# Cross-attention and feed-forward kernel on eight cores: new transfer order, smaller pieces, new PSUM homes, and 33 matmuls on a zeroed tile

### What does this kernel compute?

```
layer 0   h = layernorm(x);  q = h wq0, k = ctx wk0, v = ctx wv0          (16 heads of 16)
          scores = q k + bias(token distance, head)                       (512 x 64 per head)
          x1 = x + softmax(scores) v wo0
          h1 = layernorm(x1);  logits = h1 router_w + router_b            (8 experts)
          x2 = x1 + gate * (h1 expert_w[best] + expert_b[best])
layer 1   h = layernorm(x2);  attention as above, scaled by 1/4, no bias  -> x3 = x2 + ...
          h3 = layernorm(x3);  ternary weights (rounded w / mean|w| of each row) and a rank-16 side path
          out = x3 + (relu(h3 (Wfc + side))^2) Wproj
```

### What was edited?

Eight things change, with the arithmetic kept.

1. The constants' table of the position bias moves to the front columns; ACT loads only its 32 rows, SP loads the other columns in 128 rows. The context comes first on SP.
2. The three stores of the bias lines move from ACT's queue to SP's, behind the transfers of the expert, projection and value weights. `bst` comes directly behind `bmax`, and before it only `wfc` of the feed-forward weights. The expert weights come in two halves with a semaphore each.
3. `s0/1` is split: `sb/1` is the bias product alone, later on PE. Chunk 0's `va0`, `w0`, `v0`, `d0` now stand ahead of the first piece that reads `bmax`.
4. Pieces are cut smaller: `m` by bank, `z` on ACT by bank, normalisation and `o` by tile, the weight sums in three (`sp`, `sf0`, `sf1`), the rounding by two or one tile, the routing in three on DVE, `ub` in two (`ub`, `ua`), the last product in 4 per tile.
5. DVE's clips `tg`, `tw`, `tx` move from layer 0's experts to layer 1's attention.
6. All five orders are new.
7. All PSUM homes are new.
8. `FILL` puts 33 matmuls of 128x512 bf16 on a zeroed tile ahead of six PE pieces: 10, 8, 6, 3, 3, 3. They write the piece's own bank once it is free, ahead of the piece's own waits.

```diff
+ONEHOT = CONSTS["onehot"][1]
-FILL = {}
+FILL = {("sa", 0): 10, ("ka0", 0): 8, ("x0", 0): 6, ("q0", 0): 3, ("x0", 1): 3, ("m02", 0): 3}
...
-        ls/0 lx/0 lq0/0 lx/1 lc/0 lk0/0 le/0 bm/0 lp/0 lf/0 bt/0 lv0/0 lb/0 lk1/0 lr/0 tf/0 lv1/0 tw/0 tx/0 tg/0
+        lc/0 lo/0 lx/0 ls/0 lk0/0 lx/1 lq0/0 le0/0 le1/0 lp/0 lv0/0 bs/0 lf/0 bm/0 bt/0 lb/0 lk1/0 lr/0 lv1/0 tf/0
...
+            def line_store(c):
+                sp.wait_ge(lines16_ready, 1)
+                sp.dma_start(ld16.rearrange("(a p) h -> p a h", p=JL), lines16[:]).then_inc(lines_stored, 16)
...
-            act.dma_start(con_s[:], con).then_inc(ld_con, 16)
+            act.dma_start(con_s[0:NB, table], con[0:NB, table]).then_inc(ld_table, 16)
...
-                    if biased(l, c):
-                        pe.wait_ge(bst_loaded, 32)
-                        for m in range(KT):
...
+            def score_bias(c):
+                pe.wait_ge(bst_loaded, 32)
+                for m in range(KT):
+                    for r in range(PJ):
+                        pe.matmul(psum("s0", c, r)[:, m * W:m * W + TB], ident, bst[:, :, m * PJ + r],
+                                  start=False, stop=False, skip_group_check=True)
...
-            def outputs_ffn(ii, ms):
+            def outputs_ffn(ii, j):
...
+                    pe.wait_ge(rl_ready[j][c], 1)
+                    for m in range(2 * j, 2 * j + 2):
```

More of the change, by code:

```diff
@@ L375, in load @@
                 return piece
+            def line_store(c):
+                sp.wait_ge(lines16_ready, 1)
+                sp.dma_start(ld16.rearrange("(a p) h -> p a h", p=JL), lines16[:]).then_inc(lines_stored, 16)
+                sp.wait_ge(lines32_ready, 1)
+                for half in range(2):
+                    sp.dma_start(ld32[half].rearrange("(a p) n -> p a n", p=JL), lines32[:, :, half]).then_inc(lines_stored, 16)
             def bias_keys(c):
@@ L661, in rounded_in @@
[L661 to L672 removed]
+                    act.activation(flat(tfn[:])[:, 0:F], wp_s[:, k], ACT.Abs, accum_out=spj[:, k:k + 1]).then_inc(proj_sums_done, 1)
@@ new lines, in proj_sums, with fc_sums, piece, rounded_in @@
+                    act.wait_ge(proj_sums_done, k + 1)
+            def fc_sums(part):
+                def piece(c):
+                    act.wait_ge(ld_fc, 16)
+                    for m in range(4 * part, 4 * part + 4):
+                        act.activation(tfn[:, part], wfc_s[:, m], ACT.Abs, accum_out=sfc[:, m:m + 1]).then_inc(fc_sums_done, 1)
+                        act.wait_ge(fc_sums_done, m + 1)
+                return piece
+            def rounded_in(part):
+                def piece(c):
+                    act.wait_ge(inverses_set, 1)
+                    act.wait_ge(fc_sums_done, FT)
+                    for m in range(2 * part, 2 * part + 2):
+                        act.activation(wfc_s[:, m], wfc_s[:, m], ACT.Identity, scale=sfcr[:, m:m + 1],
+                                       bias=magic[:]).then_inc(fc_rounded, 1)
+                return piece
@@ L1027, in _ @@
                 k0=tables, bl=line_copy, **scales(G_MOE, moe_maxima, moe_after), **scales(G_FFN, lambda: None, ffn_after),
[L1028 to L1031 removed]
+                ka0=keys(0), ka1=keys(1), va0=values(0), va1=values(1), q0=queries, **{f"m{l}{k}": maxima(l, k) for l in range(2) for k in range(I * KT)},
+                d0=inverses(0), d1=inverses(1), r0=attention(0), r1=attention(1), **{f"o{'ab'[ii]}{l}": residual(l, ii) for l in range(2) for ii in range(I)},
+                **{f"n{n}a": statistics(n) for n in range(4)}, **{f"n{n}{'bc'[ii]}": normalised(n, ii) for n in range(4) for ii in range(I)},
+                x1=low_x(1), x3=low_x(3), g=route, oh=choose, gs=gates, b=chosen_bias, **{f"we{ep}": low_experts(ep) for ep in range(4)},
                 e2=experts(2), e3=experts(3), sa=side_in, st=row_scales,
```

267 lines of the change are left out of this document (126 added, 141 removed).

### What did one profiled run look like?

One profiled execution on the slowest core, in us unless ns is written; L12 is line 12 of the kernel. 1 busy time (PEld: TensorE's weight loads), 2 busy tenths in 40 slices (PEclk: granted clock), 3 DMA queues, 4 the chain that ended last, 5 costly groups with the idle time before them and its releaser, 6 DMA issues.

```text
span 136.7 us, 2125 instructions; the slowest of 8 cores (131.7 to 136.7 us)
## 1 busy us (share of the span) xinstructions
PE 100.3 (73%) x726; PEld 65.9 (48%) x726; DVE 82.2 (60%) x203; ACT 66.0 (48%) x147; POOL 44.1 (32%) x65
## 2 busy tenths in 40 slices
PE   0507868720698958999792999789397947999990
PEld 0407545310674645454340345564344835887870
DVE  0149074800008797789999969897804775357782
ACT  3000598533819999685620000345686011799700
POOL 8522600000000020209999440500082030279530
PEclk9999999996589999999999689999999996899999
DMA  3999539998600000000003860003003000000004
GB/s 100 181 278 294 188 94 182 302 234 243 242 2 2 0 5 0 0 0 0 0 5 66 190 128 0 0 5 70 7 8 73 0 0 0 5 0 0 5 0 153
DMA packets 9070, 10.47 MB, mean 77 GB/s; under 512 B 6428, under 2 KB 7364, under 8 KB 8676
## 3 DMA queue, kind: packets, MB, share of 16 engines
q1 hardware_dynamic: 8148, 10.07, 28.5%
q10 hardware_dynamic: 912, 0.26, 0.9%
HBM read 8.48 MB, written 0.55 MB: 66 GB/s over the span
## 4 chain that ended last, share of the span: by engine, by line
PE 29%; DVE 21%; DMA 21%; ACT 18%; issue 4%; SPq 2%; POOL 2%; ACTq 1%; DVEq 0%; POOLq 0%
PE ps L1054 12%; DMA bst<-bias_lines 11%; DMA bias_lines<-lines 7%; ACT prob L585 5%; PE ps L1186 4%; DMA x<-x 3%; PE ps L1371 3%; ACT wfc_s L666 3%; PE ps L1372 3%; DVE tpn L980 2%; DVE x L928 2%; ACT prob L686 2%; PE ps L1111 2%; DVE ewl L808 2%; ACT ewh L613 2%
## 5 line engine op out<-in xcount | busy, mean ns | idle before, releaser
L450 POOL TENSOR_TENSOR rstd<-ve,neghalf 128x2 f32<-128x2 f32 x8 | 5.6, 695 | 56.4 <-DVE ve L827 56.4
L1054 PE MATMUL ps<-ewh,xh 128*128 128x512 f16 x32 | 12.9, 404 | 4.2 <-DVEq L921 2.7
L553 ACT ACTIVATE xT<-ps 128x512 f32<-128x512 f32 x4 | 2.4, 597 | 24.9 <-PE ps L1111 24.9
L1054 PE MATMUL ps<-ewl,xh 128*128 128x512 f16 x32 | 12.8, 401 | 0.0
L1054 PE MATMUL ps<-ewh,xl 128*128 128x512 f16 x32 | 12.7, 398 | 0.0
L859 DVE TENSOR_REDUCE mx<-ps 128x8 bf16<-128x512 f32 x16 | 10.0, 684 | 3.1 <-PE ps L1054 3.1
L517 POOL TENSOR_TENSOR ew_s<-prob 128x512 f32<-128x512 f32 x7 | 8.4, 1212 | 7.0 <-ACT prob L686 6.9
L1186 PE MATMUL ps<-bst,con_s 128*128 128x160 f32 x16 | 5.0, 480 | 7.2 <-DMA bst<-bias_lines 7.2
L585 ACT ACTIVATE prob<-ps 128x512 f32<-128x512 f32 x16 | 8.3, 603 | 3.3 <-PE ps L1199 3.3
L1011 DVE TENSOR_TENSOR rl<-ew_s,rh 128x512 f16<-128x512 f32 x8 | 7.0, 897 | 4.6 <-POOL ew_s L517 4.6
L1111 PE MATMUL ps<-con_s,xn 128*128 128x128 f32 x32 | 6.2, 335 | 3.8 <-DVE xn L834 3.8
(11 more groups left out here) (183 smaller groups left out, 265.1 us busy)
## 6 DMA issues: line engine op xcount, KB each, us to landing
ew_s<-ew SPq DMA_DIRECT2D x1, 2048.0 KB, 13.3
wp_s<-wp SPq DMA_DIRECT2D x1, 1024.0 KB, 7.5
wfc_s<-wfc SPq DMA_DIRECT2D x1, 1024.0 KB, 13.6
wvo_s<-wvo SPq DMA_DIRECT2D x2, 512.0 KB, 10.0
bst<-bias_lines SPq DMA_DIRECT2D x2, 320.0 KB, 13.8
x<-x SPq DMA_DIRECT2D x2, 256.0 KB, 5.8
wkq_s<-wkq SPq DMA_DIRECT2D x1, 512.0 KB, 15.5
out<-x SPq DMA_DIRECT2D x4, 128.0 KB, 1.8
```

The lines of the kernel that those rows point to most:

```text
L1054: last = pe.matmul(dst, lhsT, rhs, start=n == 0, stop=n == len(terms) - 1)
```

### How fast was the old version?

| what | value |
|---|---|
| median of 3 runs (lowest to highest) | 138.46 us (137.94 to 138.52) |
| span of the profiled execution, slowest core | 136.7 us; the other cores 131.7 to 136.0 |
| outside the span (median less span) | 1.8 us |
| busy, of the span | PE 73%, DVE 60%, ACT 48%, POOL 32% |
| transfers | 10.47 MB, all but three small ones on SP's queue |
| chain that ended last | PE 29%, DVE 21%, DMA 21%, ACT 18% |

### Did it help?

Run time went down by 6.2%.

The changed kernel takes 129.56 us (median of 4 runs, 128.84 to 130.51) against 138.2 beside it: 0.938 of the kernel before, 95% interval 0.930 to 0.945, a gain of 8.6 us. It lies inside the range (119 to 131) and 5 us above the forecast of 124.6. The profiled execution is the slowest of the four (130.51 us); its slowest core is core 1, span 128.7, which is 5.9 above the forecast span of 122.8. In some executions the cores of one die run at a lower granted clock and the time is some per cent longer; the ratios are made without those, the medians of the table further down with them.

What follows compares the result with a forecast made beforehand. Bound by the wait for the bias tile (7.2 us of empty PE, then half-clock matmuls), then PE and DVE handing on to each other. -5.6 - 4.9 - 1.4 - 2.0 = -13.9: span 122.8, time 124.6 us, range 119 to 131.

Steps and rivals of the forecast that it cites:

- A: Span's start to the start of chunk 1's exponentials: 35.8 against 41.44, -5.6 us (-3.8 to -6.9).
- C: Expert stage, first expert product to x2's second statistics: 30.7 against 32.1 us, -1.4 (ends -4.5 and +3).
- The late `bst`: Rival at the bias tile's transfer: lands at 33.6 or 36, exponentials at 40, time 129; chance 0.14.
- If the clock rises after some 3 us of that: PE's early fills: clock then full, walk gives 16.7 for the first queries' copy; 18.0 taken, 19.8 if low.
- the fills hold the queries: Rival at PE's start: clock low until 14, queries' copy at 19.8, time 126.5, or 128 with DVE's wait; chance 0.08.
- 2.5 to 5.0 us of bias product ... so I expect full: PE's bias product before chunk 1's exponentials: full clock expected; `bst` hidden up to 30.4 (half clock) or 32.9 (full).
- What ends last ahead of chunk 1's exponentials is ACT: ACT's queue from the first queries' copy: 17.8 us of work sets the start of chunk 1's exponentials, 35.8.
- B: From chunk 1's exponentials to the first expert product: 8.0 against 12.9 us, -4.9 (-3.5 to -5.5).
- D: From x2's second statistics to the span's end: -2.0 us (-4 to +2), with -1.9 from chunk 0's output products alone.
- The -0.8 for the last products: Kernel's tail: interleaving the last products with hidden ones loses PE's idle 0.5 us and the end wait, -0.8.
- The clips: Rival in layer 1's attention: two clips take 1751 instead of 683 ns, 2.1 us on chunk 0's chain, 126.7; chance 0.08.
- The slow rival: Expert stage: denser PE work runs at half clock, 20.4 us more, time 145, slower than before; chance 0.04.

Runs made afterwards that it cites:

- clips back: Changed kernel with clips tg, tw, tx back inside layer 0's experts and ACT's second rounding of wp ahead of them; 131.7 us, ratio 0.951.
- all together: Changed kernel with bias tile copied to plain order, only seven fills ahead of keys, three pieces moved on PE and DVE, wfc behind tile; 130.9 us, ratio 0.945.

### Why was the prediction right, and where not?

The range held, but in part by luck: A, forecast as the largest gain, was a loss of 2.6 us, and C gave 2.1 us more than forecast, while 1.3 of its 3.5 us are a stretch at low clock on core 0 of the kernel before that most of its cores didn't have.

- **What bounds the kernel before: right.** The hole behind `bst` went, with its low clock; `bst` landed at 29 to 31 (30 forecast), `bmax` was issued at 22.7 (lines 21.6). The late `bst`, the rival with the highest chance, did not come.
- **"If the clock rises after some 3 us of that": the step that failed first.** The prediction let the fills run at half clock for 3 us and took 18.0 for the copy of the queries. On core 1 they ran so to 14.9, and the copy ended at 21.15: 3.15 us of A, and past the end after 20 that the prediction had named as a sign of being wrong. On a core where the clock rose early 18.0 is near (17.61 to 18.21 on core 2), but the slowest core counts. The rival that the fills hold the queries (126.5 to 128) named this mechanism; alone it would have made 127.8.
- **"2.5 to 5.0 us of bias product ... so I expect full": the clock was full, the product 4.83 us.** The 5.00 of the earlier trace rows was read as a price at half clock, because slice 12 was low. The columns were in the row: 16 records of 160 columns in 5.00 us, where 16 records of 256 columns take 3.62 (`ps<-wvo_s,att`). At that pace and the granted clock of its own window, 0.70, the 160 columns would have taken 3.2 us. A product's duration has to be set against one of known speed, at the clock of the same window, before the clock is blamed.
- **"What ends last ahead of chunk 1's exponentials is ACT": wrong.** PE held it, 3.62 us behind ACT. The bias product was counted from the landing of `bst` (30 to 35), while PE's own order puts it behind the maxima of chunk 1, at 38.7. ACT's queue itself took 19.2 us instead of 17.8. The three misses, 3.15 + 1.4 + 3.6, are the 8.2 us of A.
- **B: right** (7.8 for 8.0).
- **C: right in sign, too small** (-3.5 for -1.4). The sum went by the wrong engine. It had 27.1 us of DVE work and "I keep the 3.6 us in which DVE was not busy"; DVE was busy 22.8 us and idle 5.8 (the clip that stayed took 0.68 us instead of 1.75, the four `eq` 0.9 together instead of 2.4). PE's work was forecast right, 27.6, and is 27.7 of 28.6 us, and its idle time went from 3.7 us to 0.87. The end of the range given for C (-4.5) held it. On cores 1, 2 and 4 to 6 of the kernel before, C was 30.8, not 32.1; the change is worth 2.1 to 2.2 against those, and the rest of the 3.5 is the low clock of core 0.
- **D: right in sum** (48.3), and by the step that carried it: undoing it costs 2.1 us of D on cores at full clock, and 1.9 was the forecast's value. The -0.8 for the last products and the +0.7 for the pieces ahead of chunk 1's exponentials were not measured apart.
- **The clips** took 0.83 (`tg`), 0.69 and 0.73 us in their new place, so that rival is out. GpSimd was busy beside them, but with pieces of 0.4 us (`a3l`, five in 1.96 us from 92.32) and not with a long add, so the short clips don't speak against the lock. The slow rival (half clock in the experts) is out too: that stage runs at 1.00.

So the gain that was missing was lost in two places ahead of one mark, each of which could be removed.

### What carries over to other kernels?

Fill matmuls are worth their place only where the engine waits for something that is surely later than they are; ahead of a piece that other engines wait for they cost their whole length at the low clock. When a product looks slow beside a low clock, compare its time per column with another product's at the clock of its own window, and look at the step of its moving operand. When a queue is said to bound a mark, the other queues have to be walked to the same mark in their own order too. Before a difference is put down to an edit, read the same stretch on all cores: some lose 1 to 2 us to a low clock there, others don't.

### What did the runs show of the hardware?

- The fills began between 5.1 and 6.0 us on the eight cores of the changed kernel (4.2 to 6.3 in all runs with them) and kept PE busy almost without a break. Yet only on some cores had the spacing of 0.213 us set in by 11.1; on the others it came after 14, and which cores these were changed from run to run. In the run with the clips moved, whose start is that of the changed kernel, eight fills took 1.90 us at 10.48 on core 1, and the copy of the queries started at 17.73 instead of 20.55. The page's clock row said 9 through all of it.
- A stretch at low clock can follow a wait of PE and multiply its cost: 1.2 us more of waiting became 3.0 (clips back, core 1), and a product of 2.39 us took 4.40 behind a wait of 5.68 (all together). It need not: on core 3 with the clips back the same waits were followed by a clock of 1.00.
- Small DVE instructions take the time that a GpSimd add has left. In the changed kernel, DVE and POOL:

```profile
64.22 1.26 POOL L495 TENSOR_TENSOR x<-x,xT 128x512 f32<-128x512 f32 x1 [2.02 <-ACT prob L651]
64.27 1.24 DVE L933 TENSOR_TENSOR oh<-eq,m 128x16 f32<-128x16 f32 x1
65.56 1.26 POOL L495 TENSOR_TENSOR x<-x,prob 128x512 f32<-128x512 f32 x1
65.82 1.03 DVE L941 SCALAR_TENSOR_TENSOR gse<-oh,inv,gt 128x16 f32<-128x16 f32 x1
```

An instruction of 16 columns takes 1.24 us and ends with the add (65.5); `gse` takes 1.03 and ends at 66.85, the add at 66.82. The same `gse` with GpSimd's add over took 0.25. That is the exclusive lock of which the Trainium skill tells (page "SBUF — State Buffer", section "SBUF: two separate sides"), and the trace agrees. Here it costs some 1.8 us of DVE in the routing of chunk 1; whether the stage would be shorter without it was not tried.
